# Routed experts in a gated cross-attention layer: groups of 32 rows, four side by side in the matrix engine's columns, instead of 64 and two

## The chip, the cores and the metric

The kernel runs on one core of a Trainium2 chip. A core has a matrix engine (TensorE, PE in the profile; its weight loads are listed as PEld), a vector engine (VectorE, DVE), a scalar engine (ScalarE, ACT), a general engine (GpSimd, POOL), a sync engine that issues transfers (SyncE, SP) and 16 DMA engines. Each engine runs its own instruction stream in order; the streams meet through semaphores. The metric is the device time of one execution in microseconds (us); lower is better.

## The reference, cut to what matters

1024 tokens (8 x 128) of width 512 pass through a gated cross-attention (32 heads, with mask and position bias) and then through a gated mixture of experts. Only the second part is touched:

```python
logits = xt @ router_w + router_b
scores = softmax(logits) + router_bias          # 16 experts in 4 groups, 2 groups kept, then top 2
vals, idx = ...                                  # two experts per token
gate = zeros((T, E)).at[arange(T)[:, None], idx].add(vals)
for each expert e:                               # lax.scan in the reference
    h = silu(xt @ w1[e] + b1[e]) * (xt @ w2[e] + b2[e])     # 512 -> 128
    y = y + gate[:, e:e+1] * (h @ w3[e] + b3[e])            # 128 -> 512
z = silu(xt @ sw1 + sb1) * (xt @ sw2 + sb2) @ sw3 + sb3     # shared expert, width 256
x = x + tanh(g_ffn) * (y + z)
```

Every token has two experts, so there are 2048 (token, expert) rows. How many of them fall to one expert depends on the data.

## The kernel before, in words

Until about 780 us the kernel does the attention; then follow the layer norm, the router, the shared expert, the routed experts and the final sum. The routed experts don't run every token through every expert. VectorE counts the rows of each expert, rounds each count up to a multiple of HB = 64 (lines 2093 to 2111) and gives each row a slot; a block is 128 slots and holds two groups of 64, each group with one expert. The worst case fixes the number of groups at 47 and of blocks at NB = 24; all 24 are always run, those past the last used group on empty slots. `ended`, `owner_f`, `owner` (lines 2152 to 2155) give the expert of each group. `owner_ready` says that the table is there; `add_shared(t)` (line 2157) stands behind it in VectorE's order and frees the PSUM banks that TensorE's shared expert needs for tokens 4 to 7.

For each block POOL gathers 128 token rows from memory with an indirect DMA (`load_x`, line 815), TensorE turns them (`turn_x`, four transposes, line 1289), ScalarE copies the result out (`take_xbT`, line 1629), TensorE does the up-projection (`block_h`, line 1310), VectorE adds the bias rows (`add_bias`, line 2200), ScalarE applies silu (line 1664), VectorE multiplies (`gate_b`, line 2209), TensorE turns the product (`turn_h`, line 1299), VectorE copies it (`take_hT`, line 2185), TensorE does the down-projection (`block_y`, line 1318), ScalarE copies it out (`take_y`, line 1634) and POOL scatters the rows to memory (`store_y`, line 829). In `block_h` the rows of one group are the stationary operand, 64 columns wide, and go to one half of the array's columns; the two groups' matmuls are issued in turn. The first group's weights are read in place, at a register's offset into `ew12_s`; the second group's are first copied by VectorE into a fixed buffer (`copy_w12`, `copy_w3`, lines 2174 to 2180). The owners are read into registers with `value_load` on TensorE and VectorE.

All three engines walk the blocks two at a time with a skew, in a loop over j = 0, 2, ..., NB that is written out by hand. TensorE's iteration (line 1336) is: turn the tokens of blocks j+2, j+3; turn the hidden rows of j-2, j-1; up-projection of j, j+1; down-projection of j-2, j-1. VectorE's (line 2214): down-weight copies and hT copies of j-2, j-1; bias add and gate of j, then of j+1, with two register loads between add and gate; up-weight copies of j+2, j+3. ScalarE's (line 1649): token copies of j+2, j+3; silu of j, j+1; result copies of j-2, j-1.

The bias rows of all experts lie in `bias_all`, one 2 MB load (line 689) before the shared expert's end. After the blocks SP waits, with counts that VectorE computes (`stores_i`, line 2167), for the stores of the blocks that hold used groups only, and reloads two result rows per token (`y_back`, line 705, eight loads of 512 KB). VectorE adds six token tiles (line 2240), TensorE and ScalarE the other two (lines 1365 to 1376), and the output is stored.

Of the kernel before, what the change touches and what calls it, by code (L numbers as in the profile page):

```python
# [49 lines left out]
HB = P // 2  # L50
NHB = (TOP * T + E * (HB - 1)) // HB
NB = (NHB + 1) // 2
NS = 32
XB = 8
YB = 4

# [68 lines left out]
def stores(s):  # L125

    return 16 * ((s // 2 + 1) if s < KQ else KQ // 2 + 2 * ((s - KQ) // 2 + 1))

# [7 lines left out]
def build(nc, x, x_turned, ctxT, mask, gains, pbias, lnw, wa, wv, wo, sw12, sw3, ew12, eb12, ew3, rw, rb, b3, out):  # L136
    with ExitStack() as stack:
# [78 lines left out]
        spare = place("spare", [P, NS], F32)  # L216
        gate_f = place("gate_f", [P, TOP * B], F32)
# [119 lines left out]
        bias_all = place("bias_all", [P, E, 2 * P], F32, at_v)  # L337

# [3 lines left out]
        w3_b = [place(f"w3_b{n}", [P, D], F32, at_qk + SH * (2 * W12 + 8) * 4 + n * D * 4) for n in range(2)]  # L342
# [34 lines left out]
        block_no_i = small("block_no_i", [1, 2 * NB], I32)  # L377
        block_no = small("block_no", [1, 2 * NB])

# [6 lines left out]
        ended = place("ended", [1, 2 * NB, E], F32, at_rt)  # L386
        w12_b = [place(f"w12_b{n}", [P, C, 2 * P], F32, at) for n, at in enumerate((at_rt, at_b3))]
        assert C * 2 * P <= 11 * B * E
        owner_f = small("owner_f", [1, 2 * NB])
        owner = place("owner", [1, 2 * NB], I32, at_owner)  # L390
# [28 lines left out]

        y_rows = nc.dram_tensor("y_rows", (4 * T, D), F32, kind="Internal").ap()  # L420
# [8 lines left out]
        first_in, ctx_in = sem("first_in"), [sem(f"ctx_in{c}") for c in range(C)]  # L429
        small_in, wv_last_in, v_in, wo_in = map(sem, ("small_in", "wv_last_in", "v_in", "wo_in"))  # L430
# [9 lines left out]
        bias_in, x_rows_in = sem("bias_in"), sem("x_rows_in")  # L440
# [42 lines left out]
        h2_done, w_copied = sem("h2_done"), sem("w_copied")  # L483
# [6 lines left out]
        b3_split, gates_hi_done = sem("b3_split"), sem("gates_hi_done")  # L490
# [21 lines left out]
        def _(sp):  # L512
# [173 lines left out]

            sp.wait_ge(x_rows_in, 16 * B)
            sp.wait_ge(xT_psum, 1 + B)
            sp.dma_start(bias_all[:], eb12.partition_broadcast(P)).then_inc(bias_in, 16)

# [7 lines left out]

            sp.wait_ge(stores_known, 1)
            stored_blocks = [sp.value_load(stores_i[0:1, k:k + 1], min_val=HB, max_val=16 * ((NB + YB - 1) // YB))  # L700
# [16 lines left out]
        def _(pool):  # L717
# [81 lines left out]
            nc.gpsimd.iota(block_no_i[:], pattern=[[1, 2 * NB]], base=0, channel_multiplier=0).then_inc(rank_done, 1)  # L799
# [4 lines left out]
            nc.gpsimd.iota(round_up_i[:], pattern=[[-2, YB]], base=2 * YB - 1, channel_multiplier=0).then_inc(rank_done, 1)  # L804
# [5 lines left out]
            nc.gpsimd.iota(token_no_i[:], pattern=[[-2 * T, TOP], [P, B]], base=T, channel_multiplier=1).then_inc(rank_done, 1)  # L810
            for padded in (masks_before, sums[0], sums[1]):
                nc.gpsimd.memset(padded[:, 0:B], 0.0).then_inc(rank_done, 1)
# [35 lines left out]
        def _(pe):  # L848
# [431 lines left out]
            pe.wait_ge(b3_split, 2)  # L1280
# [25 lines left out]
            def owner_of(b):  # L1306
                return pe.value_load(owner[0:1, 2 * b:2 * b + 1], min_val=0, max_val=E - 1)
# [997 lines left out]
```

## Time and profile before

| what | before |
|---|---|
| timed runs: median (lowest to highest) | 941.92 us (941.07 to 942.86) |
| profiled execution: span from first to last instruction | 939.9 us |
| PE busy | 926.8 us, 99% |
| DVE busy | 680.8 us, 72% |
| ACT busy | 390.2 us, 42% |
| POOL busy | 271.9 us, 29% |
| granted TensorE clock, mean | 0.999 |

The profile gives the span of its execution, not that execution's whole time; the timed runs' median is 2.0 us above the span, and that difference is taken as what lies around it. Busy shares are means over the whole span, and a matmul counts as busy while it is in the pipeline, so that PE's 99% does not say that every stage is bound by it. In a timeline row the columns are: start in us from the span's start, duration in us, engine, line, operation, result and operands, shapes, count, and in brackets how long the engine had been idle and what ended that. In the chain the columns are start, duration and the engine with its result and line. Rows with a count are merged neighbours.

### The profile page before, as it was taken

How to read it: one execution, taken by the hardware profiler on the slowest of the kernel's cores; microseconds unless marked ns; L12 is line 12 of the kernel's file. 1: busy time of each engine (PE TensorE's matmuls, PEld its weight loads, DVE VectorE, ACT ScalarE, POOL GpSimd, SP SyncE). 2: the span in 40 equal slices, each digit the busy share in tenths (PEclk: the TensorE clock that was granted, in tenths of full speed). 3: DMA queues.
4: the chain of work that ended last, by engine and by line, in shares of the span. 5: the costliest groups of instructions: out<-in, count | busy, mean ns of one | idle time of the engine just before them, and what ended most of it. 6: DMA issues, size and time to landing. Idle time of an engine off the chain costs nothing.

```text
span 939.9 us, 14146 instructions
## 1 busy us (share of the span) xinstructions
PE 926.8 (99%) x4983; PEld 762.9 (81%) x4983; DVE 680.8 (72%) x1136; ACT 390.2 (42%) x976; POOL 271.9 (29%) x251
## 2 busy tenths in 40 slices
PE   9999999999999999999999999999999999999997
PEld 7888888888888788888888988989989887775553
DVE  6877889666666854654758787877878877796776
ACT  6334444333233332312655454555545425324342
POOL 1253333434242143002212232222222202125643
PEclk9999999999999999999999999999999999999999
DMA  7657453545455545457948556375562508764438
GB/s 257 219 204 247 140 196 134 185 151 179 158 173 185 181 176 188 154 201 261 328 164 298 191 184 231 112 261 163 193 243 100 183 1 332 280 235 135 143 101 286
DMA packets 66885, 182.20 MB, mean 194 GB/s; under 512 B 7439, under 2 KB 11807, under 8 KB 65280
## 3 DMA queue, kind: packets, MB, share of 16 engines
q1 hardware_dynamic: 61184, 170.00, 51.8%
q0 software_dynamic: 3840, 10.49, 3.5%
q10 hardware_dynamic: 1792, 0.80, 0.3%
q8 instruction: 41, 0.67, 0.3%
q14 instruction: 28, 0.23, 0.1%
HBM read 122.54 MB, written 60.83 MB: 195 GB/s over the span
## 4 chain that ended last, share of the span: by engine, by line
PE 75%; DVE 6%; issue 1%; DMA 1%; POOL 0%; ACT 0%; DVEq 0%
PE ps_job L853 7%; PE ps_job L855 7%; PE ps_job L854 7%; PE ps_attn L1069 6%; PE ps_score L1041 6%; PE ps_attn L1314 4%; PE ps_turn L1055 3%; PE ps_job L1326 2%; PE ps_score L913 1%; PE ps_attn L913 1%; PE ps_attn L915 1%; PE ps_score L915 1%; PE ps_score L914 1%; PE ps_attn L914 1%; PE ps_score L984 1%; PE ps_attn L983 1%
## 5 line engine op out<-in xcount | busy, mean ns | idle before, releaser
L784 POOL TENSOR_TENSOR score_bias<-mask_bias,pos_bias 128x1024 f32<-128x1024 f32 x32 | 76.8, 2400 | 292.4 <-DVE probs L1914 183.2
L1387 ACT ACTIVATE probs<-probs,neg_max 128x128 f32<-128x128 f32 x256 | 99.5, 392 | 95.7 <-DVE neg_max L1917 95.7
L745 POOL TENSOR_TENSOR w_sum<-w_raw 128x256 f32<-128x256 f32 x30 | 23.5, 785 | 175.6 <-PE ps_score L915 75.0
L1069 PE MATMUL ps_attn<-pT,v_s 128*128 128x128 f32 x512 | 62.7, 276 | 0.4 <-ACT pT L1377 0.2
L1041 PE MATMUL ps_score<-kq_s 128*128 128x128 f32 x512 | 62.4, 275 | 0.0
L1069 PEld LDWEIGHTS ps_attn<-pT,v_s 128*128 128x128 f32 x512 | 59.8, 192 | 1.0 <-ACT pT L1377 0.7
L1041 PEld LDWEIGHTS ps_score<-kq_s 128*128 128x128 f32 x512 | 59.8, 192 | 0.2
L1941 DVE TENSOR_TENSOR acc<-ps_job,acc 128x512 f32<-128x512 f32 x56 | 37.9, 686 | 29.7 <-PE ps_job L855 29.7
L1377 ACT ACTIVATE w_hi<-w_raw 128x768 fp32r<-128x768 f32 (+3 forms) x38 | 31.3, 823 | 61.8 <-PE ps_attn L915 27.6
L1377 ACT ACTIVATE w_hi<-w_sum 128x1024 fp32r<-128x1024 f32 x30 | 31.8, 1061 | 56.1 <-POOL w_sum L750 56.1
L1914 DVE TENSOR_TENSOR probs<-ps_score,score_bias 128x512 f32<-128x512 f32 x64 | 43.7, 683 | 15.1 <-PE ps_score L1041 12.5
L1377 ACT ACTIVATE pT<-ps_turn 128x512 f32<-128x512 f32 x64 | 34.5, 591 | 45.7 <-PE ps_turn L1055 45.7
L853 PE MATMUL ps_job<-wo_hi,attn_even_lo 128*128 128x512 f32 x128 | 51.2, 400 | 0.0
L855 PE MATMUL ps_job<-wo_hi,attn_even_hi 128*128 128x512 f32 x128 | 50.1, 391 | 0.0
L854 PE MATMUL ps_job<-wo_lo,attn_even_hi 128*128 128x512 f32 x128 | 49.9, 390 | 0.0
L1387 ACT ACTIVATION_READ_ACCUMULATOR probs<-probs,neg_max 128x1 f32 x256 | 48.7, 190 | 0.0
L1743 DVE TENSOR_TENSOR w_lo<-w_raw,w_hi 128x768 fp32r<-128x768 f32 (+1 forms) x31 | 42.3, 1366 | 7.6 <-ACT w_hi L1377 7.3
L1928 DVE TENSOR_TENSOR probs<-probs,row_scale 128x512 f32<-128x512 f32 x64 | 44.3, 692 | 2.2
L1917 DVE TENSOR_REDUCE neg_max<-probs 128x4 f32<-128x512 f32 x64 | 43.9, 686 | 2.2
L1314 PE MATMUL ps_attn<-ew_s,xbT 128*64 x192 | 44.0, 382 | 1.1 <-issue 0.6
L1314 PE MATMUL ps_attn<-w_b,xbT 128*64 128x256 f32 x192 | 44.0, 383 | 0.0
L1748 DVE TENSOR_TENSOR w_lo<-w_sum,w_hi 128x1024 fp32r<-128x1024 f32 x30 | 36.8, 1225 | 5.0 <-ACT w_hi L1377 1.5
(481 smaller groups left out, 2654.2 us busy)
## 6 DMA issues: line engine op xcount, KB each, us to landing
kq<-st SPq DMA_DIRECT2D x32, 1024.0 KB, 4.9
kq_s<-kq SPq DMA_DIRECT2D x64, 512.0 KB, 4.5
v_s<-v_all SPq DMA_DIRECT2D x8, 2048.0 KB, 10.4
w_raw<-wa_dram SPq DMA_DIRECT2D x31, 512.0 KB, 5.7
v_all<-st SPq DMA_DIRECT2D x24, 512.0 KB, 3.7
wo_raw<-wo_dram SPq DMA_DIRECT2D x8, 1024.0 KB, 7.4
ew_s<-ew_dram SPq DMA_DIRECT2D x4, 2048.0 KB, 12.9
v_raw<-wv_dram SPq DMA_DIRECT2D x11, 512.0 KB, 6.5
```

The costliest lines, as they stand in the source:

```text
L784: nc.gpsimd.tensor_tensor(score_bias[:], mask_bias[:], pos_bias[:, i % 2].unsqueeze(1).broadcast_to([P, B, P]), ALU.add).then_inc(bias_rea ...
L853: nc.tensor.matmul(psum, l_lo, r_hi, start=(k == 0), stop=False)
L854: nc.tensor.matmul(psum, l_hi, r_lo, start=False, stop=False)
L855: last = nc.tensor.matmul(psum, l_hi, r_hi, start=False, stop=(closed and k == n - 1))
L1041: last = nc.tensor.matmul(ps_score[half][:, cols(b)], kq_s[:, i % 2, 1, tok], kq_s[:, i % 2, 0, tok], start=True, stop=True)
L1069: last = nc.tensor.matmul(ps_attn[half][:, cols(b)], v_s[g % 2][:, BH * half + b, cols(j)], pT[:, half, cols(b)], start=True, stop=True)
L1314: last = nc.tensor.matmul(ps_attn[k][half * HB:(half + 1) * HB, 0:2 * P], xbT[b % 4][:, cols(2 * c + half, HB)], w, start=(c == 0), stop=( ...
L1377: return nc.scalar.activation(dst, src, ACT.Copy)
L1387: last = nc.scalar.activation(probs[i % 2][:, half, b], probs[i % 2][:, half, b], ACT.Exp, bias=neg_max[:, i % 2, half, b:b + 1], accum_ou ...
L1914: V.tensor_tensor(probs[i % 2][:, half], ps_score[half][:].rearrange("p (b k) -> p b k", b=BH), score_bias[:, BH * half:BH * (half + 1)], ...
L1917: V.tensor_reduce(neg_max[:, i % 2, half], probs[i % 2][:, half], AX.X, ALU.max, negate=True)\
L1928: V.tensor_tensor(probs[i % 2][:, half], probs[i % 2][:, half], row_scale[:, half].unsqueeze(2).broadcast_to([P, BH, P]), ALU.mult).then_i ...
```

## The change

Groups are rounded up to HB = 32 slots, and a block holds Q = 4 of them, so that the worst case is 79 groups in NB = 20 blocks. `block_h` and `block_y` issue four matmuls in turn, each with 32 stationary columns, to the four quarters of the array's columns. Only the first group's weights are read in place. VectorE copies the second and third group's weights; ScalarE copies the fourth group's (`third_w12`, `third_w3`) and reads its owner into a register. TensorE waits for ScalarE's copies too (`third_copied`). In ScalarE's order the first such copies stand between the first token copies, those of later blocks behind each silu, and those of the down weights at the iteration's end.

The bias goes another way: VectorE computes the owner of each group also down the partitions (`group_owner`, three operations ahead of the owner table), POOL gathers one bias row per group (80 rows) behind its fifth token load, SP writes them to memory and loads, for each block, four rows each repeated over 32 partitions into one of four buffers; a load waits until the buffer's last add is done. `add_bias` is one instruction over 128 partitions instead of two over 64. The 2 MB load goes away. SP's wait for the stores stands behind these loads in its order.

```diff
-HB = P // 2
+Q = 4
+HB = P // Q
 NHB = (TOP * T + E * (HB - 1)) // HB
-NB = (NHB + 1) // 2
+NB = (NHB + Q - 1) // Q
...
# SP
-            sp.dma_start(bias_all[:], eb12.partition_broadcast(P)).then_inc(bias_in, 16)
...
+            sp.wait_ge(bias_gathered, 16)
+            sp.dma_start(bias_rows, bias_rows_s[:]).then_inc(x_rows_in, 16)
+            sp.wait_ge(x_rows_in, 16 * (B + 1))
+            sp.wait_ge(owner_ready, 2)
+            for b in range(NB):
+                if b >= BB:
+                    sp.wait_ge(hb_biased, b - BB + 1)
+                sp.dma_start(bias_b[b % BB][:], bias_rows[Q * b:Q * (b + 1)].unsqueeze(1).broadcast_to([Q, HB, 2 * P]))\
+                  .then_inc(bias_in[b % BB], 16)
...
# POOL
                 if b == XB_FIRST:
+                    pool.wait_ge(owner_ready, 1)
+                    nc.gpsimd.indirect_dma_start(
+                        out=bias_rows_s[:], out_offset=None, in_=eb12,
+                        in_offset=bass.IndirectOffsetOnAxis(ap=group_owner[0:Q * NB, 0:1], axis=0),
+                        bounds_check=E - 1, oob_is_err=False).then_inc(bias_gathered, 16)
                     pool.wait_ge(shared_psum, B)
...
# PE
-                    for half, w in enumerate((ew12_s[:, e, c], w12_b[k][:, c])):
-                        last = nc.tensor.matmul(ps_attn[k][half * HB:(half + 1) * HB, 0:2 * P], xbT[b % 4][:, cols(2 * c + half, HB)],
+                    for q, w in enumerate((ew12_s[:, e, c], *(some[:, c] for some in w12_b[k]))):
+                        last = nc.tensor.matmul(ps_attn[k][q * HB:(q + 1) * HB, 0:2 * P], xbT[b % 4][:, cols(Q * c + q, HB)],
                                                 w, start=(c == 0), stop=(c == C - 1))
...
+                pe.wait_ge(third_copied, third_w3_count(b))
...
-                for half, w in enumerate((w3_s[:, e], w3_b[k][:])):
+                for q, w in enumerate((w3_s[:, e], *(some[:] for some in w3_b[k]))):
...
+                        pe.wait_ge(third_copied, third_w12_count(b))
...
# ACT
+            def third_w12(b, e):
+
+                copy(w12_b[b % 2][2][:], ew12_s[:, e]).then_inc(third_copied, 1)
+
+            def third_w3(b, e):
+
+                copy(w3_b[b % 2][2][:], w3_s[:, e]).then_inc(third_copied, 1)
...
             take_xbT(0)
+            act.wait_ge(owner_ready, 2)
+            act.wait_ge(ew12_in, 16 * 4)
+            thirds = [third_owner(0), third_owner(1)]
+            third_w12(0, thirds[0])
             take_xbT(1)
+            act.wait_ge(shared_psum, B)
+            third_w12(1, thirds[1])
...
+                        if b + 2 < NB:
+                            thirds.append(third_owner(b + 2))
+                            third_w12(b + 2, thirds[b + 2])
...
+                for b in (j, j + 1):
+                    if b < NB:
+                        third_w3(b, thirds[b])
...
# DVE
-            chain(V.tensor_tensor(ended[:], block_no[:].unsqueeze(2).broadcast_to([1, 2 * NB, E]),
-                                  end[0:1].unsqueeze(1).broadcast_to([1, 2 * NB, E]), ALU.is_ge))
+            chain(V.tensor_tensor(group_ended[:], group_no[:].broadcast_to([P, E]), end, ALU.is_ge))
+            chain(V.tensor_reduce(group_owner_f[:], group_ended[:], AX.X, ALU.add))
+            V.tensor_scalar(group_owner[:], group_owner_f[:], float(E - 1), None, ALU.min).then_inc(owner_ready, 1)
+            chain(V.tensor_tensor(ended[:], block_no[:].unsqueeze(2).broadcast_to([1, Q * NB, E]),
+                                  end[0:1].unsqueeze(1).broadcast_to([1, Q * NB, E]), ALU.is_ge))
...
             def copy_w12(b):
-                V.tensor_copy(w12_b[b % 2][:], ew12_s[:, owners[2 * b + 1]]).then_inc(w_copied, 1)
+                for q in range(2):
+                    last = V.tensor_copy(w12_b[b % 2][q][:], ew12_s[:, owners[b][q]])
+                last.then_inc(w_copied, 1)
...
             def add_bias(b):
                 k = b % 2
+                dve.wait_ge(bias_in[b % BB], 16 + 16 * (b // BB + 1))
                 dve.wait_ge(hb_psum, b + 1)
-                for half in range(2):
-                    some = slice(half * HB, (half + 1) * HB)
-                    last = V.tensor_tensor(h_b[k][some, :], ps_attn[k][some, 0:2 * P], bias_all[some, owners[2 * b + half]],
-                                           ALU.add)
-                last.then_inc(hb_biased, 1)
+                V.tensor_tensor(h_b[k][:], ps_attn[k][:, 0:2 * P], bias_b[b % BB][:], ALU.add).then_inc(hb_biased, 1)
```

`copy_w3` changes as `copy_w12` does; the bias addends' semaphore of the shared expert is renamed, and the counts for the stores are computed with 4 groups a block instead of 2.

## Rows read from the trace of the kernel before

**Rows 1.** The chain that ended last, merged, two iterations of the block loop.

```profile
875.26 3.67 PE ps_attn L1314 x32
878.94 1.72 PE ps_job L1326 x8
...
881.90 3.66 PE ps_attn L1314 x32
```

**Rows 2.** Busy time in one stretch: PE, PEld, DVE, ACT, POOL, clock, DMA, GB/s.

```profile
880.00:900.00 20.00, 20.00 (x154) 11.75 (x150) 14.04 (x36) 8.00 (x18) 12.73 (x12) 1.00 0.48 142
```

**Rows 3.** Timeline of PE, one pair of the up-projection.

```profile
882.14 0.38 PE L1314 MATMUL ps_attn<-ew_s,xbT 128*64 x1
882.15 0.38 PE L1314 MATMUL ps_attn<-w_b,xbT 128*64 128x256 f32 x1
```

**Rows 4.** Timeline of DVE, one iteration.

```profile
890.58 0.86 DVE L2205 TENSOR_TENSOR h_b<-ps_attn,bias_all 64x256 f32<-64x256 f32 x2 [0.53 <-PE ps_attn L1314]
892.01 0.29 DVE L2212 TENSOR_TENSOR h_gate_b<-silu_b,h_b 128x128 f32<-128x128 f32 x1 [0.57 <-ACT silu_b L1664]
...
893.74 0.29 DVE L2212 TENSOR_TENSOR h_gate_b<-silu_b,h_b 128x128 f32<-128x128 f32 x1 [0.55 <-ACT silu_b L1664]
893.95 1.29 DVE L2175 COPY w_b<-ew_s 128x1024 f32 x2
895.15 0.76 DVE L2178 COPY w_b<-w_s 128x512 f32 x2
895.92 0.49 DVE L2188 COPY hT_b<-ps_score 128x128 f32<-128x128 f32 x2
```

**Rows 5.** Timeline at the end: ACT, POOL, SP and DVE.

```profile
913.68 1.07 ACT L1377 ACTIVATE y_out<-ps_job 128x512 f32<-128x512 f32 x2
...
915.03 1.14 POOL L833 DMA_INDIRECT y_rows<-y_out,row_of  x1 [4.23 <-ACT y_out L1377]
916.48 0.99 POOL L833 DMA_INDIRECT y_rows<-y_out,row_of  x1 [0.30 <-issue]
...
919.15 3.98 SPq L705 DMA_DIRECT2D y_back<-y_rows  x8
...
927.66 8.79 DVE L2240 SCALAR_TENSOR_TENSOR acc<-y_back,gate_f,acc 128x512 f32<-128x512 f32 x12
```

**Rows 6.** DMA issues of three stretches: operation, KB each, us from issue to landing.

```profile
y_back<-y_rows SPq DMA_DIRECT2D x2, 512.0 KB, 11.2
...
xb<-x_rows,token_of POOLq DMA_INDIRECT x5, 5.0
...
out_dram<-acc ACTq DMA_DIRECT2D x2, 256.0 KB, 2.6
```

**Rows 7.** The chain that ended last, before the block loop and at its start.

```profile
837.12 0.96 DVE ended L2152
...
838.11 0.95 DVE owner_f L2154
...
847.27 0.61 ACT xbT L1377
...
849.13 1.90 PE ps_attn L1314 x16
...
851.41 0.32 DVEq L2183
```

**Rows 8.** Timeline of POOL, the fifth token load, and a store.

```profile
841.93 1.00 POOL L816 DMA_INDIRECT xb<-x_rows,token_of  x1 [0.30 <-issue]
...
894.82 1.31 POOL L833 DMA_INDIRECT y_rows<-y_out,row_of  x1 [1.07 <-ACT y_out L1377]
```

**Rows 9.** Groups of ACT instructions: line, result, count, busy us, mean ns, idle before.

```profile
L1377 ACT ACTIVATE v_hi<-v_raw 128x1024 fp32r<-128x1024 f32 x20 | 20.7, 1055 | 7.3 <-POOL v_raw L761 5.2 <-PE ps_turn L984 1.6 <-DVE v_raw L1700 0.3
...
L1377 ACT ACTIVATE xbT<-ps_turn 128x512 f32<-128x512 f32 x24 | 13.0, 597 | 8.8 <-PE ps_turn L1296 8.8
L1377 ACT ACTIVATE y_out<-ps_job 128x512 f32<-128x512 f32 x24 | 12.9, 587 | 1.7 <-DMA y_rows<-y_out,row_of 1.7
```

More of the change, by code:

```diff
@@ L335, in build @@
         assert (XB - XB_FIRST + YB - 2 + 2) * D + len(SUMMED) * TOP * P <= 2 * SH * T
-        bias_all = place("bias_all", [P, E, 2 * P], F32, at_v)
         y_back = place("y_back", [P, B, TOP, D], F32, at_ctx_hi)
         assert TOP * B * D <= (E // 2) * W12
-        w3_b = [place(f"w3_b{n}", [P, D], F32, at_qk + SH * (2 * W12 + 8) * 4 + n * D * 4) for n in range(2)]
+        at_w3 = at_qk + SH * (2 * W12 + 8) * 4
+        w3_b = [[place(f"w3_b{n}_{q}", [P, D], F32, at) for q, at in enumerate(some)]
+                for n, some in enumerate(((at_w3, at_w3 + D * 4, at_b3 + 2 * D * 4),
+                                          (at_w3 + 2 * D * 4, at_w3 + 3 * D * 4, at_b3 + 3 * D * 4)))]
         cursor = [at_wo]
@@ L376, in build @@
         at_owner = cursor[0]
-        block_no_i = small("block_no_i", [1, 2 * NB], I32)
-        block_no = small("block_no", [1, 2 * NB])
+        block_no_i = small("block_no_i", [1, Q * NB], I32)
         row_no = place("row_no", [P, P], F32, at_row_no)
@@ L385, in build @@
         gates_hi = place("gates_hi", [P, B, 1 + E], F32R, at_sums)
[L386 to L390, printed above, removed]
+        ended = place("ended", [1, Q * NB, E], F32, at_rt)
+        assert Q * NB <= 10 * B
+        w12_size = C * 2 * P * 4
+        w12_b = [[place(f"w12_b{n}_{q}", [P, C, 2 * P], F32, at) for q, at in enumerate(some)]
+                 for n, some in enumerate(((at_v, at_v + w12_size, at_rt),
+                                           (at_v + 2 * w12_size, at_v + 3 * w12_size, at_b3)))]
+        bias_b = [place(f"bias_b{n}", [P, 2 * P], F32, at_rt + w12_size + n * 2 * P * 4) for n in range(BB)]
+        assert at_rt + w12_size + BB * 2 * P * 4 <= at_sums
+        owner = place("owner", [1, Q * NB], I32, at_owner)
         round_up_i = small("round_up_i", [1, YB], I32)
@@ L418, in build @@
         x_rows = nc.dram_tensor("x_rows", (T, D), F32, kind="Internal").ap()
+        bias_rows = nc.dram_tensor("bias_rows", (Q * NB, 2 * P), F32, kind="Internal").ap()
         y_rows = nc.dram_tensor("y_rows", (4 * T, D), F32, kind="Internal").ap()
@@ L810, in _ @@
             nc.gpsimd.iota(token_no_i[:], pattern=[[-2 * T, TOP], [P, B]], base=T, channel_multiplier=1).then_inc(rank_done, 1)
+            nc.gpsimd.iota(group_i[:], pattern=[[0, 1]], base=0, channel_multiplier=1).then_inc(rank_done, 1)
             for padded in (masks_before, sums[0], sums[1]):
@@ L1306, in owner_of @@
             def owner_of(b):
-                return pe.value_load(owner[0:1, 2 * b:2 * b + 1], min_val=0, max_val=E - 1)
+                return pe.value_load(owner[0:1, Q * b:Q * b + 1], min_val=0, max_val=E - 1)
             def block_h(b, e):
@@ L1322, in block_y @@
                     pe.wait_ge(w_copied, NB + 1)
+                pe.wait_ge(third_copied, third_w3_count(b))
                 if b >= 2:
                     pe.wait_ge(yb_sbuf, b - 1)
-                for half, w in enumerate((w3_s[:, e], w3_b[k][:])):
-                    last = nc.tensor.matmul(ps_job[k][half * HB:(half + 1) * HB, :], hT_b[k][:, cols(half, HB)], w,
+                for q, w in enumerate((w3_s[:, e], *(some[:] for some in w3_b[k]))):
+                    last = nc.tensor.matmul(ps_job[k][q * HB:(q + 1) * HB, :], hT_b[k][:, cols(q, HB)], w,
                                             start=True, stop=True)
                 last.then_inc(yb_psum, 1)
-            pe.wait_ge(owner_ready, 1)
+            pe.wait_ge(owner_ready, 2)
             pe.wait_ge(ew12_in, 16 * 4)
@@ L2174, in copy_w12, with owners_of @@
             def copy_w12(b):
-                V.tensor_copy(w12_b[b % 2][:], ew12_s[:, owners[2 * b + 1]]).then_inc(w_copied, 1)
+                for q in range(2):
+                    last = V.tensor_copy(w12_b[b % 2][q][:], ew12_s[:, owners[b][q]])
+                last.then_inc(w_copied, 1)
             def copy_w3(b):
-                last = V.tensor_copy(w3_b[b % 2][:], w3_s[:, owners[2 * b + 1]])
+                for q in range(2):
+                    last = V.tensor_copy(w3_b[b % 2][q][:], w3_s[:, owners[b][q]])
                 if b == NB - 1:
                     last.then_inc(w_copied, 1)
-            def owner_of(b):
-                return dve.value_load(owner[0:1, b:b + 1], min_val=0, max_val=E - 1)
+            def owners_of(b):
+                return [dve.value_load(owner[0:1, Q * b + q:Q * b + q + 1], min_val=0, max_val=E - 1) for q in (1, 2)]
             def take_hT(b):
```

52 lines of the change are left out of this document (33 added, 19 removed).

## The prediction, as put on record before the run

> **What bounds the kernel now.** The chain that ended last, read first, is TensorE from the first slices to about 927 us; what matters here is its stretch from 849 to 927 us, the 24 blocks of the routed experts. One iteration of its loop takes two blocks: 3.66 us of up-projection (16 matmul pairs for two blocks, 0.229 us a pair), 1.72 us of down-projection, then transposes, and the next iteration starts 6.64 us after the last [rows 1]. The 20 us window there says that nothing else limits: PE busy 20.00 of 20, clock 1.00, DVE 14.04, ACT 8.00, POOL 12.73 [rows 2]. The two halves of a block run side by side: the second matmul of a pair starts 0.01 us after the first and each lasts 0.38 us, while a new pair comes only every 0.21 to 0.23 us [rows 3].
>
> VectorE's own order of one iteration (timeline) is: bias add of block j, gate, bias add of j+1, gate, two copies of up weights, two of down weights, two hT copies, then 0.5 to 0.7 us idle until the next up-projection ends [rows 4]. So DVE has little room.
>
> The end is where I look hardest. The reload of the results (y_back, 8 loads) waits only for blocks that hold real rows. Routing the reference's inputs sends 1024, 827, 76, 74, 29 and 18 rows to six experts: 35 groups of 64, so 18 of the 24 blocks are real and six are padding. The trace agrees: SP issues y_back at 919.15, just after the store of the 18th block (POOL 916.48) has landed, while TensorE runs four padding blocks more [rows 5]. The final adds start at 927.66, when DVE leaves the block loop, and run 8.79 us without a gap; the end, 939.9, is 3.45 us behind them. The last y_back load is issued at about 922.7 and lands 11.2 us later [rows 6], at 933.9, which is 14.75 us after the first issue; the adds of the sixth and last tile, 1.47 us (8.79 / 6), start at 934.98. So y_back was only 1.1 us from being late itself.
>
> **What the change does to that.** In groups of 32 the same rows make 66 groups, 17 real blocks of 20. Three padding blocks remain, where six stood. Dropping 24 to 20 removes mainly padding: of the work that y_back waits for, one block in 18 goes, and block 16 (the last real one) comes in the same loop iteration, j=18, as block 17 did. What decides is therefore the start of the loop, nine iterations, and the tail from there. Call A(j) the start of the bias add of block j.
>
> *TensorE per block.* 16 narrow matmuls instead of 8 for the up-projection, 4 instead of 2 for the down. The trace has no four-wide form. From below: four beside each other cost what two do, 1.83 + 0.86 us a block, since two start 0.01 us apart and overlap wholly [rows 3]. From above: only two at a time, twice that, 3.66 + 1.72. I take the lower, as the nearer row. TensorE's iteration then stays 6.64 us.
>
> *VectorE per iteration.* The bias adds become one instruction of 0.43 us instead of two (0.86). Copies double: four up copies at 0.60 us (two start 1.20 before the next group) are 2.40, four down copies at 0.385 are 1.54; the hT pair stays 0.49 [rows 4]. From bias add to gate it was 1.43: 0.86 of adds, and 0.57 in which silu and two register loads run. Silu alone gives 0.43 + 0.03 + 0.31 + 0.05 = 0.82. The loads begin 0.17 after the add and the second ends near 1.1 [rows 7]. I take 1.1 for the first gate and 1.2 for the second, since ACT then has a weight copy between its silus. Sum: 1.1 + 0.33 + 1.2 + 0.21 + 2.40 + 1.54 + 0.49 = 7.27. From below, both gates at 0.82: 6.6. From above, the gates no earlier than they come now at their latest (1.43 and 1.7) and copies slowed by half a microsecond: 8.6. POOL's descriptor instructions collide with DVE's copies now: one that starts among them, at 894.82, takes 1.31 us [rows 8], those that start clear of them 0.98 to 1.14 [rows 5]. With twice the copies I add 0.2: **7.5 us an iteration**. DVE takes the bound from TensorE, which then idles some 0.9 us per iteration.
>
> The Trainium skill (SBUF — State Buffer, Who interferes with whom) says that a 32-bit SBUF copy on VectorE takes a port pair that GpSimd needs to write DMA descriptors, and that the later one of the two waits in full. The trace agrees in kind, not in size: at 894.82 the copies had 1.09 us to go [rows 4, 8], so a full wait would have made 2.1 us of 1.02, and 1.31 were taken. Its full form is a rival below.
>
> *ScalarE per iteration.* A third set of copies lands here: 2 × 1.06 for 128x1024, 2 × 0.6 for 128x512 [rows 9], two register loads of 0.32 [rows 7]; with 1.09 + 1.07 for xbT and y_out pairs and 0.62 silu that is 6.7 us. It fits in 7.5 but not in much less.
>
> *Before the loop.* Three small DVE ops (an hT copy of 0.25 is the nearest row [rows 4]) put in about 0.63 us, and the owner table grows from 768 to 1280 elements on one partition: 0.96 and 0.95 become about 1.59 each, +1.26 [rows 7]. Together +1.9 on DVE, and nothing hides it: the chain runs through these ops to the first shared add, which frees the bank that TensorE needs next. (One more cast on DVE, one more iota on POOL and b3's changed semaphore cost 0.1 us at most: the router's exponent on ACT and POOL's early finish cover them.) The first xbT copy moves from 847.27 to 849.2. Then ACT reads two registers (0.65) and copies weights (1.06) *before* the second xbT copy (0.6), for which TensorE's fourth transpose (0.65 with the hop) waits, and this stands ahead of the first up-projection in order: 849.2 + 0.6 + 0.65 + 1.06 + 0.6 + 0.65 = 852.75 against 849.13, **+3.6 us**. A(0), which was 851.24 (0.17 ahead of the first register load), goes to 854.85.
>
> *The bias rows.* POOL's gather comes after five x loads, so at 843.2 [rows 8]; it lands 3.7 to 5.0 later [rows 6], the write to memory and the load of block 0 cost about 2.6 each (the out store of 256 KB) and 0.4 of issue: 853 to 855. SP's four loads of down weights stand ahead of them in its queue, but they have landed before the gather has. It hides behind the late start; if it doesn't, about 1 us. I take A(0) = 855.2 (854.3 to 857). The removed 2 MB load ran while the router's chain on DVE set the pace, so removing it gives nothing. The later bias loads run three blocks ahead on SP, over 10 us, and are hidden too. SP's wait for y_back stands behind them, but they are all issued by A(17).
>
> *The tail.* A(18) = 855.2 + 9 × 7.5 = 922.7. Silu of block 19 ends about 1.95 after A(18), and then ACT takes y of block 16. Before, from that copy (913.68) to y_back's issue (919.15) it took 5.47, of which 1.45 was the 18th block's store [rows 5]: 4.0. So y_back starts at 928.65 instead of 919.15. DVE has left the loop by about 927 and now waits for y_back: 14.75 to the last landing, 1.47 add, 3.45 to the end, 19.7 in all. End: **948.3 us**, 8.4 above 939.9. Around the span the timed runs hold 2.0 more (median 941.92), so **950.3**, said as 950.
>
> **Rivals.** (a) *VectorE keeps up.* The gates shrink to 0.82 and the loop runs at TensorE's 6.64. Then A(18) = 854.3 + 59.8 = 914.1, y_back at 920.05, end 939.75, or 938.5 where the loads land 1.2 sooner with no out stores among them: 940.5 to 941.8, same or just faster. It decides at an iteration of 6.7 us. For it: the idle before each gate is a wait, not work. Against it: the sum of DVE's instructions alone, without gates' waits, is already 2.40 + 1.54 + 0.49 + 0.86 + 0.58 = 5.9, and both gates must wait on ACT, which itself needs 6.7.
> (b) *Copies and descriptors exclude each other.* POOL issues four DMAs per iteration, 1.02 + 0.30 each, 5.3 us; with 3.94 of copies that is 9.3 per iteration. A(18) = 938.9, end 964.5, time 966. For it: the 1.31 us beside copies. Against it: that is 0.3 more, not the 1.09 the copies still ran.
> (c) *The narrow matmuls don't run four wide.* 2 × (3.66 + 1.72) + 1.24 = 12.0 per iteration; A(18) = 963, end 989, time 991. Nothing in the trace speaks for it but that it was never done here.
>
> **How the numbers follow.** Forecast, DVE-bound loop with y_back late: 0.72, itself 943 (6.7 us an iteration) to 960 (8.6). (a) 0.13, (b) 0.09, (c) 0.06. The range takes in the forecast, most of (a) and stops short of (b): 941 to 964. A change of 0.2% (1.9 us) is about what a measurement of this kernel can tell. Faster by more than that needs an iteration under 6.6 and no late bias: 0.05. Within it: 0.10, the rest of (a) and the forecast's lowest part. Slower: 0.85.
>
> **What would show it.** Right: the up-projection of two blocks still 3.6 to 3.7 us; block iterations 7 to 8 us, VectorE without idle but for the gates, TensorE with a gap before each up-projection; the first up-projection near 852.7; y_back issued near 928 and the final adds broken by waits for it. Wrong: iterations of 6.6 us (a), POOL instructions of 2 us beside copies (b), up-projections of 7 us (c), or final adds still running without gaps, which would mean that the padding blocks did set the end.

## The result and the profile after

The kernel after takes 945.75 us (median of 4 runs, 945.2 to 946.75), the kernel before, run beside it, 941.51. The ratio is 1.0044 [1.0032, 1.0056]: 4.2 us slower, where 8.4 were forecast. The profiled execution took 945.3 us with a span of 943.4, 3.5 above the span of before: A(0) comes 3.2 us later, the nine iterations to A(18) take 63.8 us instead of 59.3, and from A(18) to the reload (which waits for block 16 now, not 17) and from there to the end it is 2.6 and 1.5 us less. TensorE's count rises to 5283 matmuls, VectorE's busy time is 681.9 us, ScalarE's 414.4.

First the chain of waits after, merged, at the start of the block loop and at the end (start us, us, what):

```profile
837.49 1.40 DVE ended L2217
838.91 1.49 DVE owner_f L2219
...
850.08 0.10 ACT w_b L1416
850.19 0.86 issue
851.05 0.59 ACT xbT L1416
...
852.40 3.63 PE ps_attn L1351 x64
...
919.95 0.60 ACT y_out L1416
...
921.32 2.85 DMA y_rows<-y_out,row_of
924.19 0.38 SPq L736
...
925.63 6.54 DMA y_back<-y_rows
932.22 3.58 PE ps_turn L1407 x4
```

These answer [rows 1], [rows 5] and [rows 7]. The two owner instructions take 1.40 and 1.49 us where they took 0.96 and 0.95; ScalarE's weight copy at 850.08 stands between the two token copies; the first up-projection starts at 852.40 instead of 849.13. It is still 3.63 us for two blocks, now in 64 matmuls instead of 32. The reload (y_back) is issued at 924.19 instead of 919.15.

The 20 us window of the loop that answers [rows 2], with the same columns (busy PE, PEld, DVE, ACT, POOL, clock, DMA share, GB/s):

```profile
880.00:900.00 20.00, 19.52 (x269) 10.90 (x270) 15.82 (x41) 15.94 (x30) 10.93 (x9) 1.00 0.57 169
```

TensorE, 20.00 before, now has gaps. No single engine is full: the bound is an order of instructions that passes between VectorE and ScalarE. One iteration in VectorE's timeline shows it (answers [rows 4]):

```profile
889.64 0.41 DVE L2273 TENSOR_TENSOR h_b<-ps_attn,bias_b 128x256 f32<-128x256 f32 x1
890.43 0.29 DVE L2278 TENSOR_TENSOR h_gate_b<-silu_b,h_b 128x128 f32<-128x128 f32 x1 [0.38 <-ACT silu_b L1717]
890.66 0.42 DVE L2273 TENSOR_TENSOR h_b<-ps_attn,bias_b 128x256 f32<-128x256 f32 x1
892.01 0.29 DVE L2278 TENSOR_TENSOR h_gate_b<-silu_b,h_b 128x128 f32<-128x128 f32 x1 [0.92 <-ACT silu_b L1717]
892.22 2.50 DVE L2241 COPY w_b<-ew_s 128x1024 f32 x4
894.62 1.54 DVE L2246 COPY w_b<-w_s 128x512 f32 x4
896.09 0.48 DVE L2256 COPY hT_b<-ps_score 128x128 f32<-128x128 f32 x2
896.48 0.41 DVE L2273 TENSOR_TENSOR h_b<-ps_attn,bias_b 128x256 f32<-128x256 f32 x1
```

Read start to start: 0.79 to the first gate, 0.23 to the second add, 1.35 to the second gate, 0.21, 2.40 of up copies, 1.47 of down copies, 0.39 of hT: 6.84 us, with no wait but the two for silu. The second add shows no wait for TensorE. Over the loop the bias adds A(0), A(2) ... A(18) start at 854.40, 861.93, 869.08, 875.94, 882.79, 889.64, 896.48, 903.73, 911.09 and 918.20: 7.09 us an iteration on average, 6.85 in the middle.

### The profile page after: what moved, and what is told of

Its sections match the earlier page's. It is cut to its first block, busy times and chain, and to the rows that moved or that the text cites. A ratio compares the mean times of both kernels' runs of the same rounds, so it can differ in the third digit from the quotient of the medians.

```text
span 943.4 us, 14831 instructions
## 1 busy us (share of the span) xinstructions
PE 915.6 (97%) x5283; PEld 753.5 (80%) x5283; DVE 681.9 (72%) x1136; ACT 414.4 (44%) x1004; POOL 267.1 (28%) x245
## 4 chain that ended last, share of the span: by engine, by line
PE 69%; DVE 8%; issue 2%; DMA 2%; ACT 1%; DVEq 1%; POOL 0%; ACTq 0%; SPq 0%; POOLq 0%
PE ps_job L890 7%; PE ps_job L892 7%; PE ps_job L891 7%; PE ps_attn L1106 6%; PE ps_score L1078 6%; PE ps_turn L1092 3%; PE ps_score L950 1%; DVE w_b L2241 1%; PE ps_score L952 1%; PE ps_attn L950 1%; PE ps_attn L952 1%; PE ps_score L951 1%; PE ps_attn L951 1%; PE ps_attn L1020 1%; PE ps_score L1020 1%
## 5 line engine op out<-in xcount | busy, mean ns | idle before, releaser
L1351 PE MATMUL ps_attn<-ew_s,xbT 128*32 x160 | 36.4, 380 | 5.0 <-issue 2.9
L779 POOL TENSOR_TENSOR w_sum<-w_sum,w_raw 128x256 f32<-128x256 f32 x30 | 38.2, 1274 | 2.3
```

## The experiments

All were compared with runs of the kernel before on the same chip. The ratio is what counts. The positions come from one profiled execution each, which may lie up to 3.7 us off its kernel's median; so iterations are read from A(0) or A(2), and tails from the reload's issue.

```
run                          ratio to before           A(0)    A(18)   reload   span   span - reload
before                       1                         851.24  910.54  919.15   939.9  20.75
after                        1.0044 [1.0032, 1.0056]   854.40  918.20  924.19   943.4  19.2
1  before, 20 blocks         0.9976 [0.9966, 0.9987]   852.40  911.50  919.64   939.9  20.3
2  VectorE copies one group  1.0005 [0.9995, 1.0016]   857.33  915.77  922.51   941.7  19.2
3  no ScalarE copies         1.0038 [1.0024, 1.0052]   851.89  917.00  922.97   942.0  19.0
4  2 and 3 together          0.9989 [0.9979, 0.9999]   852.18  913.24  919.99   939.0  19.0
5  reads at the head         1.0043 [1.0026, 1.0059]   854.28  916.59  922.75   942.0  19.25
6  real blocks first         1.0028 [1.0018, 1.0039]   858.78  -       926.56   945.6  19.0
7  owner table late          1.0043 [1.0028, 1.0057]   855.80  919.34  925.33   944.4  19.1
8  after, 18 blocks          1.0018 [1.0008, 1.0029]   854.05  -       920.59   940.1  19.5
9  registers read once       1.0002 [0.9989, 1.0015]   853.93  912.98  919.05   937.9  18.85
10 TensorE kept busy         1.0060 [1.0046, 1.0075]   858.62  922.16  928.16   949.2  21.0
11 first copy early          1.0041 [1.0026, 1.0056]   853.57  918.82  924.81   944.8  20.0
12 all together              1.0009 [0.9998, 1.0020]   850.79  -       917.70   939.1  21.4
13 reads between copies      1.0049 [1.0036, 1.0062]   855.96  918.57  924.74   944.5  19.8
14 reads and start           1.0011 [1.0002, 1.0020]   851.52  914.33  920.49   941.2  20.7
15 14, real blocks first     1.0002 [0.9993, 1.0010]   851.27  -       919.79   939.5  19.7
```

A(18) is left out where the order of the last iteration differs.

**1. Is it the number of blocks?** In the kernel before, `NB = 20` in place of 24.

> The kernel before, with its number of blocks set to 20 instead of 24; four padding blocks are left out, the 18 real ones stay. Theory (the reload of the results after the last real block sets the end): the block loop ends some 13 us earlier, y_back is issued at about 919.2 as before, the final adds then wait for it, and the end moves by only the slack of y_back, 1.0 to 1.5 us: span 938.4 to 938.9. Rival (the number of blocks sets the time): two iterations of 6.64 us less, span about 926.6.

Two iterations, some 13 us, went, and 0.24% came of it. The end hangs on the reload behind the last real block, as [rows 5] said. What the change saves in blocks is therefore nearly free of value, and what it adds to a real block or ahead of the loop counts.

**2 to 4. Which copies?**

```
-  for q in range(2):                                   # 2, VectorE (w3 alike): one group's copy
-      last = V.tensor_copy(w12_b[b % 2][q][:], ew12_s[:, owners[b][q]])
+  last = V.tensor_copy(w12_b[b % 2][1][:], ew12_s[:, owners[b][1]])
-  thirds.append(third_owner(b + 2))                    # 3, ScalarE: reads, copies and their waits out
-  third_w12(b + 2, thirds[b + 2])
```

> The changed kernel, in which VectorE copies only the third group's weights; the second group multiplies by the third's, so the second group's copies (1.21 + 0.74 us an iteration) are left out. Theory (VectorE's chain sets the iteration of 6.85 us): iteration falls to TensorE's 6.64, VectorE waits for the up-projection again, A(18) near 914.5, span 939 to 940.5. Rival (TensorE's narrow matmuls or ScalarE's copies set it): iteration stays 6.85 to 7.1, span 943 to 943.5.

> The changed kernel without ScalarE's copies, their register loads and the waits for them; the fourth group multiplies by the third's weights. Theory: the second gate of an iteration comes at 0.8 instead of 1.36 us after its bias add, the iteration falls to TensorE's 6.64; ahead of the loop the second token copy no longer stands behind a weight copy, so the first up-projection starts near 850.5 instead of 852.4. Span 937 to 938.5. Rival (only VectorE's own copies matter): iteration stays above 6.8, and the span falls only by what the start gives, 1.9 us, to 941.5.

> The changed kernel with one set of copies instead of three: VectorE copies the third group's weights, the second, third and fourth group multiply by them, ScalarE copies nothing. Theory: TensorE alone sets the iteration, with four narrow matmuls side by side costing what two wide ones did: 6.64 us, span 937 to 938.5, as without ScalarE's copies. Rival (four-wide matmuls cost TensorE something that the copies now hide): iteration 6.8 or more.

Experiments 2, 3, 4 and 9 leave copies or reads out, so that some groups are multiplied by other weights than their own. From A(2) to A(18) the iteration is 6.53 us in experiment 2, 6.54 in 4, and 6.97 in 3 (7.03 in the kernel after). The theories of 2 and 4 held for it, though their spans, 941.7 and 939.0, ended above the 939 to 940.5 and 937 to 938.5 expected. With VectorE's copies halved, TensorE is full again (20.00 of 20 in the same window), and its iteration takes 6.54 us where it took 6.64 before: four narrow matmuls beside each other cost no more than two wide ones. In experiment 3 the theory missed: with ScalarE's copies gone the second gate still came 1.20 us after its add, and the loop hardly gained. So ScalarE's copy between the silus is not all that holds the second gate. VectorE's own two register reads (L2251 in the kernel after) stand there too: in experiment 3 a silu had ended at 884.50 and its gate came at 884.94, and in one of the longer iterations of the kernel after the chain runs through these reads up to the gate:

```profile
898.09 0.17 DVEq L2251
...
898.57 0.30 DVEq L2251
898.91 0.18 DVEq L2251
...
899.20 0.09 DVE h_gate_b L2278
```

What the gate gained in experiment 3 its up copies lost: four took 2.60 to 2.62 us, start to start, instead of 2.40, one of them 0.88 us long instead of 0.69, with a store of POOL among them.

**5, 9 and 13. The register reads.** VectorE and ScalarE read each group's owner into a register. The kernel after does it between add and gate.

```
-  if b + 2 < NB:                                       # 5: to the head of the iteration,
-      owners.append(owners_of(b + 2))                  #    silus ahead of ScalarE's copies
   gate_b(b)
+  owners.append(owners[b % 2])                         # 9: as 5, only blocks 0 and 1 are read
   last = V.tensor_copy(w12_b[b % 2][q][:], ew12_s[:, owners[b][q]])
+  some.append(owner_read(b + 2, q))                    # 13: behind each up copy
```

> The kernel after, whole, with only the order of small instructions moved: VectorE's and ScalarE's owner register loads of both blocks stand at the head of the iteration, and ScalarE does both silus before its two third-group weight copies. Theory (VectorE's order sets the loop, and its second gate of 1.34 to 1.37 us is a silu that stands behind a weight copy and behind register loads): both gates come 0.75 to 0.9 us after their bias add, the iteration falls from 7.09 to TensorE's 6.55 to 6.65 us, and the reload of the results is issued 4 to 5 us earlier than its 924.19; time 941 to 942. Rival (the copies alone fill VectorE, or ScalarE with its 6.7 us becomes the bound): the iteration stays at 6.85 or above and the time at 944.5 to 946.

> The order of experiment 5 (both silus ahead of ScalarE's weight copies), and VectorE and ScalarE read their owner registers only for blocks 0 and 1 and use them for every block: groups 2 to 4 are multiplied by the wrong experts' weights, all instructions but 3 register reads a block stay. Theory (the last 0.3 us by which VectorE's order exceeds TensorE's are its register reads, some 0.3 us each, four an iteration): the gaps before the down-weight copies go, the iteration falls from 6.9 to TensorE's 6.55 us, A(18) comes 3 us or more earlier than in experiment 5 relative to A(0), time 941 to 942.5. Rival (the copies themselves, slowed by GpSimd's descriptors or by ScalarE, fill the iteration): it stays at 6.8 us or more, time 944 to 945.

> The kernel after, whole; VectorE's and ScalarE's owner registers are read two blocks earlier, each read standing right behind one of the long up-weight copies (VectorE 0.60 us, ScalarE 1.06 us), and both silus stand ahead of ScalarE's copies. As many reads as before. Theory (a read costs only where no copy runs beside it): the reads hide, gates come 0.8 us after their adds, and the iteration is 6.5 to 6.6 us as in experiment 9; time 941 to 942.5. Rival (each read holds VectorE's order wherever it stands): 6.8 to 6.95 us as in experiment 5, time 944.5 to 945.5.

VectorE's timeline in experiment 5, then 13: both gates come 0.79 us after their adds, but an idle stretch that waits for nothing ("issue") has opened between copies.

```profile
884.80 2.67 DVE L2244 COPY w_b<-ew_s 128x1024 f32 x4
...
887.94 1.44 DVE L2249 COPY w_b<-w_s 128x512 f32 x4 [0.46 <-issue]
```

```profile
888.49 1.43 DVE L2245 COPY w_b<-ew_s 128x1024 f32 x2 [0.52 <-issue]
```

And in experiment 9, with the same order and hardly any reads:

```profile
893.35 0.41 DVE L2276 TENSOR_TENSOR h_b<-ps_attn,bias_b 128x256 f32<-128x256 f32 x1
894.13 0.29 DVE L2281 TENSOR_TENSOR h_gate_b<-silu_b,h_b 128x128 f32<-128x128 f32 x1 [0.38 <-ACT silu_b L1720]
894.72 0.42 DVE L2276 TENSOR_TENSOR h_b<-ps_attn,bias_b 128x256 f32<-128x256 f32 x1 [0.29 <-PE ps_attn L1351]
895.52 0.29 DVE L2281 TENSOR_TENSOR h_gate_b<-silu_b,h_b 128x128 f32<-128x128 f32 x1 [0.38 <-ACT silu_b L1720]
895.73 2.49 DVE L2244 COPY w_b<-ew_s 128x1024 f32 x4
898.14 1.43 DVE L2249 COPY w_b<-w_s 128x512 f32 x4
```

Here the second add waits for TensorE again (0.29 us). The iteration, A(0) to A(18), is 7.09 us after, 6.92 in experiment 5, 6.96 in 13 and 6.56 in 9. In 5 the theory held for the gates and missed the iteration. Experiments 5 and 9 differ in the reads alone, VectorE's four and ScalarE's two: they cost 0.36 us an iteration, or more, as TensorE is the bound in 9. That a copy running beside a read would cover it, the theory of 13, fell: a gap of 0.5 us stayed. In the kernel after the reads of the first gate stand in a wait that is there anyhow (silu), which is why that gate is as early as without them.

**6, 8, 12 and 15. What stands behind the last real block.** In 6, in the last pair's iteration:

```
+  if j == NB - 2:
+      for b in (j - 2, j - 1):
+          block_y(b, owners[b])        # ahead of block_h of the padding blocks j, j + 1
```

with the copies of y and hT moved likewise; in 8, `NB = 18`.

> The kernel after, whole, but in the last loop iteration the down-projections of blocks 16 and 17 and the copies of their results stand ahead of the up-projections of padding blocks 18 and 19. Theory (the reload of the results, which waits for block 16 and for nothing behind it, sets the end): the loop up to block 18 is unchanged, the reload is issued 2.5 to 3.6 us earlier than its 924.19, and the time falls by as much, to 942.2 to 943.3. Rival (the end of the block loop, all 20 blocks, sets the end, since VectorE's final adds come behind it): the loop's end does not move, and the time stays at 945.3 to 946.2.

> The kernel after with 18 blocks in place of 20: two of its three padding blocks are left out (only padding rows are lost). Theory (the end hangs on the last real block, 16): nine iterations of 7.1 us as before, minus the up-projection of blocks 18 and 19 (3.6 us) that stood between the last silu and block 16's down-projection; the reload is issued 2.7 to 3.7 us earlier than 924.19 and the time is 942 to 943. Rival (the number of blocks sets the time): one iteration of 6.85 to 7.1 us goes, time 938.6 to 939. Second rival (the tail is set by the final adds' own work, not by the reload): no gain over 0.5 us.

From A(16), the reload is issued 13.10 us later in the kernel after (924.19 - 911.09), 11.31 in experiment 6 and 9.76 in 8, so 1.8 and 3.3 us sooner; the ratios fall by 0.16% and 0.26%, 1.5 and 2.4 us. The theory held for 8; 6 gave less than the 2.5 us expected, since the moved down-projection then waits 1.71 us for ScalarE's weight copy.

**7 and 11. The start.** In 7 the three instructions of the owner table go behind `add_shared(3)`; in 11 `third_w12(0, thirds[0])` and the reads go ahead of `take_xbT(0)`.

> The kernel after, whole, with the three instructions of the owner table on VectorE moved behind the last shared add, off the chain to the first block. Theory (the table's longer compare and sum cost 1.34 us more than before, with nothing beside them, and the start of the loop moves the end one for one): the bias add of block 0 starts 1.3 to 2.8 us earlier than 854.40 and the time falls by about as much, to 943 to 944.4. Rival (the table is hidden, or the bias rows' way over memory, 848.7 plus its landing, then sets the start): the first bias add moves by under 0.5 us and the time stays at 945.3 to 946.2.

> The kernel after with ScalarE's two owner register reads and its first third-group weight copy put ahead of both first token copies, into the time from 840 to 848 us in which ScalarE idles. Theory (this copy between the two token copies is what makes the first up-projection late, the +3.6 us of the prediction being in part this 1.7 us): the second token copy starts 1.0 to 1.5 us earlier than 851.05, the first up-projection 1.0 to 1.5 us earlier than 852.40, and the time falls by as much, to 944.2 to 944.8. Rival (the weights or the first bias rows land too late, and the first bias add, at 854.40, waits for its load instead): the up-projection moves, but the bias add by less than 0.5 us, and the time is 945.2 to 945.8.

Neither gained, and neither expectation held. In the profiled execution of 7 the clock fell twice. Its windows (columns as above):

```profile
836.00:838.00 2.00, 2.00 (x6) 1.52 (x6) 1.21 (x6) 0.00 (x0) 1.56 (x2) 0.50 1.06 411
...
852.00:854.00 2.00, 2.00 (x22) 0.99 (x24) 0.72 (x2) 2.00 (x6) 1.70 (x2) 0.52 0.79 248
```

At 836 us the shared experts' matmuls ran at 0.43 us instead of 0.23, so the shared add, freed from the table, still started only at 840.23 (840.60 after). Behind the first token copies TensorE was busy 1.36 of the two us from 848 and 0.51 of those from 850, and then the first block ran at 0.52, almost all of it at 0.50, the lower of its two levels (1.2 GHz). In the kernel after TensorE was busy 1.65 and 0.23 us in these two windows, 1.88 of the four us in place of 1.87, and the clock stayed at 1.00. The first two blocks' row in the chain of 7:

```profile
852.12 5.32 PE ps_attn L1351 x64
```

5.32 us instead of 3.63. What the edit is worth at the full clock shows in experiments 14 and 15, which contain it: there the add starts at 838.59 and 838.38, and the first token copy at 847.28 and 847.12 instead of 848.62, 1.3 to 1.5 us sooner, as the theory had it. In the execution of 11 the clock fell at 842 us and again at 860, and A(0) to A(4) took 16.08 us instead of 14.68, with the chain now running through the token loads. Such falls stand at the first blocks in the executions of 2, 6, 10 and 13 too, whose A(0) is late in the table. In 11's chain:

```profile
849.83 0.19 issue
850.01 6.53 DMA xb<-x_rows,token_of
```

One execution each can't say how much of the missing gain in the medians is the clock and how much these loads; that stays open.

**10. The end.** 32 more matmuls of 128x128 behind the last down-projection.

> The kernel after with 32 more matmuls of 128x128 by a tile of ones (some 7 us, their result is overwritten) on TensorE behind the last down-projection, where it idles from 924.7 to 932.2 us waiting for the reload. Theory (TensorE's idle there drops the granted clock to 0.50, at which the eight matmuls of the last two tiles' sums take 0.86 to 0.90 us each instead of 0.43, and these end the chain): the clock stays 1.00, the two sums take 2.6 us each less time overlapped, the end moves from y_back + 19.2 to y_back + 17.3 to 18.0, time 944 to 944.6. Rival (VectorE's adds and their landings set the end anyway, 0.7 us behind): the gain is at most 0.7 us, 945.0 to 945.8.

The theory fell. Windows of the kernel after at the end show both why it was formed and why it fell:

```profile
926.00:930.00 4.00, 0.00 (x0) 0.00 (x0) 2.15 (x3) 0.00 (x0) 1.21 (x2) 0.83 1.03 390
930.00:934.00 4.00, 1.78 (x2) 0.84 (x3) 2.75 (x5) 0.00 (x0) 0.00 (x0) 0.50 1.06 377
934.00:938.00 4.00, 4.00 (x9) 1.81 (x8) 2.71 (x5) 0.60 (x1) 0.00 (x0) 0.82 1.02 378
938.00:942.00 4.00, 1.24 (x3) 0.19 (x1) 1.24 (x2) 0.60 (x1) 0.00 (x0) 1.00 1.05 405
```

The clock is 0.50 when TensorE begins the last sums, and the chain runs through these. But the DMA share is 1.02 or more in all four: 8 reloads of 512 KB and 8 stores of 256 KB are 6.29 MB, 16.2 us at their mean of 388 GB/s. With the clock held at 1.00, experiment 10's sums take 1.98 us instead of 3.58, and TensorE and VectorE, here in their timelines, wait for the last reloads instead:

```profile
939.97 1.98 PE L1409 MATMUL ps_turn<-y_back,gate_diag 128*128 128x512 f32 x4 [1.20 <-DMA y_back<-y_rows]
...
942.25 2.99 DVE L2308 SCALAR_TENSOR_TENSOR acc<-y_back,gate_f,acc 128x512 f32<-128x512 f32 x4 [2.13 <-DMA y_back<-y_rows]
```

So faster sums alone gain nothing: behind them stand the transfers. How much the half clock would cost beside transfers as short as those of the kernel after is not shown, since experiment 10's took longer. Why the tail is 1.5 to 2.2 us longer in runs 10, 12 and 14 than in the kernel after is open.

**12, 14 and 15. All that gained, together.** 12 is 5, 6, 7, 11, the bias gather behind two token loads, and 20 matmuls as in 10; 14 is 13, 7, 11 and the gather; 15 is 14 with 6.

> The kernel after, whole, with all orders that gained: ScalarE's first weight copy early, owner table behind the shared adds, bias rows gathered behind two token loads, both silus ahead of the weight copies, down-projections of blocks 16 and 17 ahead of the padding blocks, and 20 matmuls that keep TensorE busy before the last sums. Theory (start, iteration and tail each move the end one for one): start 1.3 us earlier, nine iterations 1.5 us shorter, reload 1.8 to 2.8 us earlier, tail 1.2 to 1.9 us shorter: 6 to 7.5 us off 945.75, so 938 to 940, faster than the kernel before. Rival (each gain uncovers another wait of 1 us or more): 941 to 943.

> Experiment 13's kernel with the start of experiment 12 (ScalarE's first weight copy ahead of the token copies, owner table behind the shared adds, bias rows gathered behind two token loads); the tail is left as in the kernel after, and there are no extra matmuls. Theory (start and iterations move the end one for one, and the tail from the reload's issue is 19.0 to 19.5 us of transfers): first bias add near 851, A(18) near 910, reload near 916, time 936.5 to 938.5, faster than the kernel before. Rival (the earlier loop uncovers another wait, as in experiment 12): 940 to 942.

> Experiment 14's kernel, with the down-projections of blocks 16 and 17 ahead of the padding blocks' up-projection as in experiment 6. Theory (the reload comes 1.8 to 2.5 us earlier and moves the end): 1.0 to 2.5 us less than experiment 14. Rival (the reload's transfers then run beside the padding blocks' stores and VectorE's last copies, as in experiment 12, whose tail was 21.4 us): within 0.8 us of experiment 14.

A(0) came at 850.8 to 851.5, as in the kernel before, so the start can be had back: 2.9 to 3.6 us of it, where 7 and 11 each showed under 1. Their ratios are 1.0009, 1.0011 and 1.0002: level with the kernel before or just above, none ahead of it. Part of it is lost again. In 14 and 15 the second block's add waits 1.06 and 1.22 us for its bias load, and the first iteration takes 7.81 and 7.97 us instead of 7.44 in 13:

```profile
853.67 0.42 DVE L2288 TENSOR_TENSOR h_b<-ps_attn,bias_b 128x256 f32<-128x256 f32 x1 [1.06 <-DMA bias_b<-bias_rows]
```

The bias rows' way over memory, hidden in the kernel after, is the next wait once the start is earlier. 14 missed its 936.5 to 938.5 mainly by the iteration (6.98 us, since 13 had failed) and by a tail of 20.7; 15 gained 1.6 us on it, as its theory had it. No version that keeps all blocks and weights beat the kernel before.

## Why the prediction came out as it did

The direction held, and the mechanism in the main: VectorE's order takes the bound, the reload sets the end, fewer blocks give next to nothing. The size missed, in one term above all.

- **The iteration, the step that failed.** The prediction put 7.5 us; the trace has 7.09 on average, 6.85 in the steady part. Nine times 0.41 is 3.7 of the 4.9 us by which the predicted end (948.3) lies above the measured one (943.4). By its terms, against the iteration shown: first gate 0.79 (1.1 predicted), gaps 0.23 and 0.21 (0.33 and 0.21), second gate 1.35 (1.2), up copies 2.40 (2.40), down copies 1.47 (1.54), hT 0.39 (0.49), extra for descriptors some 0.12, within the 1.47 of the down copies (0.2, and 0.03 of rounding). The first gate was mis-sized: the two register reads were taken to lengthen it, but they run beside the add and silu. The later iterations' 7.25, 7.36 and 7.11 are longer by 0.3 to 0.5, mainly in the second gate, which comes 1.53, 1.92 and 1.53 us after its add. Register reads stand there: VectorE's in the first (the chain shown with experiment 3) and the last (silu had ended at 913.42, the gate came at 913.66); ScalarE's, ahead of its weight copy, in the second, where its idle time grows from 0.33 to 0.87 us. Why these reads took longer is open.

```profile
897.56 1.06 ACT L1416 ACTIVATE w_b<-ew_s 128x1024 f32 x1 [0.33 <-issue]
...
905.35 1.06 ACT L1416 ACTIVATE w_b<-ew_s 128x1024 f32 x1 [0.87 <-issue]
```

- **Copies and descriptors, rival (b).** Copies ran from 892.22 to 896.1, and POOL's store among them, at 894.20, took 1.38 us, others 1.08 to 1.16. So some 0.3 us fell on POOL. The copies lost less: the up copies kept their 0.60 us, and one down copy an iteration took 0.54 us where the others took 0.41 to 0.43 (four take 1.54 us, and 1.42 at 860.19, where no store ran). The full form of (b), with every copy shutting every store out, would have made 3 us of this store, as the copies had 1.9 us to go; it did not happen. Here the prediction took the page too far: the Trainium skill (SBUF — State Buffer, Who interferes with whom) gives the shared port pair to the one that issues first for its whole instruction, and the four copies are four instructions. The one under way at 894.20 had some 0.5 us to run (an estimate from the copies' starts and their 0.69 us), and the 0.3 us agree with a wait of that order. So does the store at 894.82 in the kernel before, 0.3 us longer with some 0.4 of its copy to run (an estimate made likewise).
- **Four wide, rival (c).** Falsified. TensorE's timeline has the pattern of [rows 3], with three more beside the first:

```profile
881.98 0.38 PE L1351 MATMUL ps_attn<-ew_s,xbT 128*32 x1
881.99 0.39 PE L1351 MATMUL ps_attn<-w_b,xbT 128*32 128x256 f32 x3
882.20 0.38 PE L1351 MATMUL ps_attn<-ew_s,xbT 128*32 x1
```

A new four starts 0.22 us after the last, as a pair did. The Trainium skill (TensorEngine Tiling (Array Packing), Theoretical Speedup) gives up to 4 times for a dimension of 32 or less, and up to 2 times for 64; the trace agrees as far as it goes, with 64 narrow matmuls in 3.63 us where 32 wide ones took 3.66. No run here shows one narrow matmul alone.
- **VectorE keeps up, rival (a).** It did not happen, but experiments 2, 4 and 9 made it happen (6.53 to 6.56 us), and their ratios, 0.9989 to 1.0005, are near what (a) priced: same or just faster.
- **Before the loop.** The owner table's two long instructions cost 0.98 us more (1.26 predicted), and the shared add behind it starts at 840.60 instead of 839.26: 1.34 later instead of 1.9. The first up-projection came at 852.40 (852.75), A(0) at 854.40 (855.2). That nothing hides the table was right: experiments 14 and 15 got as much back by moving it.
- **Bias rows.** Hidden as predicted: gather at 843.96, store at 846.99, first load at 848.66, and the first add, at 854.40, waits for TensorE. The cover is thin: in experiments 3 and 4, where the loop came some 2.3 us earlier, the second block's add waited 1.05 and 1.10 us for its bias load, and in 14 and 15 it did so again.
- **The tail.** A(18) to reload 5.99 us (5.95 predicted), reload to end 19.2 (19.7). The final adds are broken by waits for the reload, as predicted. The size held, in part by luck, as the path did not: the prediction ended on VectorE's adds, the trace on the sums of the last two tiles on TensorE, at half clock, with the transfers full beside them.

## What to carry to other kernels

Before a change that drops work from a loop, find which iteration the end waits for: work behind it is nearly free, and so is removing it. Price an engine's iteration as start to start of its own instructions, with register reads laid beside the waits that are there anyway, and not as a sum of every instruction. When one engine's excess is removed, ask what is full beside the next link of the chain: here the transfers of the tail stood right behind sums at half clock, and faster sums gained nothing.

## What the runs showed of the hardware that was not expected

- Where TensorE had gaps, ahead of the loop and at the end, the granted clock fell from 1.00 to 0.50, and ahead of the loop it did so in some executions only: the first up-projection took 3.63 us (after) or 5.32 (experiment 7, with nearly the same work of TensorE in the four us ahead of it). The kernel after had mean clocks of 0.993 to 0.996 in its four runs, its profile 0.996 with the fall at the end alone.
- Register reads, four on VectorE and two on ScalarE an iteration, cost at least 0.36 us an iteration at its head (experiment 5 against 9) and 0.40 behind copies (13 against 9); beside the wait for the first silu they cost nothing that shows.
